# Moving three pieces of VectorE work within the self-attention part of a two-layer transformer kernel

**Profile.** One profiled execution on the slowest core, in us unless ns is written; L12 is line 12 of the kernel. 1 busy time (PEld: TensorE's weight loads), 2 busy tenths in 40 slices (PEclk: granted clock), 3 DMA queues, 4 the chain that ended last, 5 costly groups with the idle time before them and its releaser, 6 DMA issues.

```text
span 1819.8 us, 35363 instructions
## 1 busy us (share of the span) xinstructions
PE 1735.1 (95%) x12177; PEld 1562.9 (86%) x12177; DVE 1271.2 (70%) x3001; ACT 736.8 (40%) x1542; POOL 643.7 (35%) x504
## 2 busy tenths in 40 slices
PE   6799999999999998899999999999999999999998
PEld 5789898898888877889898888889889887888887
DVE  4467677776777676667676666676766687876776
ACT  4344434344443444343433444433334444443443
POOL 0111111111111107544444544444554416655665
PEclk8999999999999998999999999999999999999999
DMA  4001010010110041111111111111111131121100
GB/s 163 8 16 39 27 39 27 26 37 26 32 34 26 30 156 30 41 47 42 45 44 37 46 46 33 45 39 42 46 46 37 41 99 62 35 68 38 35 13 24
DMA packets 102371, 80.41 MB, mean 44 GB/s; under 512 B 9617, under 2 KB 100885, under 8 KB 101781
## 3 DMA queue, kind: packets, MB, share of 16 engines
q1 hardware_dynamic: 102292, 79.41, 15.1%
HBM read 41.62 MB, written 16.78 MB: 32 GB/s over the span
## 4 chain that ended last, share of the span: by engine, by line
PE 82%; DVE 10%; issue 3%; ACT 2%; DMA 1%; POOL 1%; SPq 0%; DVEq 0%; POOLq 0%; ACTq 0%
PE b_proj L509 28%; PE b_out L509 19%; PE b_score L509 18%; PE b_pv L509 10%; PE b_pv L745 3%; PE b_misc L509 2%; DVE keys L1523 2%; DVE U L1286 1%; PE b_misc L587 1%; DVE keys L1509 1%; DVE summed L1435 1%; ACT prob L1056 1%; DMA qT<-in_L_xattn_Wo_dram 1%; DVE qT L1689 1%; ACT k_sq L1022 0%
## 5 line engine op out<-in xcount | busy, mean ns | idle before, releaser
L509 PE MATMUL b_proj<-hT,weights 128*128 128x256 f32 x3456 | 435.7, 286 | 13.2 <-DVE keys L1509 11.5
L509 PEld LDWEIGHTS b_proj<-hT,weights 128*128 128x128 f32 x3456 | 423.2, 193 | 16.2 <-issue 14.1
L509 PE MATMUL b_out<-weights,U 128*128 128x512 f32 (+1 forms) x2048 | 394.7, 346 | 3.3 <-DVE summed L1436 3.3
L509 PEld LDWEIGHTS b_out<-weights,U 128*128 128x128 f32 x2048 | 313.3, 189 | 75.6 <-issue 15.7
L1752 POOL TENSOR_TENSOR prob<-prob,sm 128x512 f32<-128x512 f32 x128 | 141.7, 1128 | 585.9 <-DVE sm L1406 393.5
L509 PEld LDWEIGHTS b_score<-keys,qT 128*128 128x128 f32 x2048 | 248.9, 192 | 4.5
L509 PE MATMUL b_score<-keys,qT 128*128 128x64 f32 (+1 forms) x2048 | 246.5, 274 | 0.0
L1286 DVE TENSOR_TENSOR U<-b_pv,U 128x512 fp32r<-128x512 f32 x256 | 164.4, 683 | 89.7 <-ACT U L959 89.2
L959 ACT ACTIVATE U<-b_pv 128x512 fp32r<-128x512 f32 x256 | 139.9, 595 | 205.1 <-PE b_pv L509 204.2
L959 ACT ACTIVATE qT<-b_proj,norm_w 128x256 f32<-128x256 f32 x256 | 107.5, 471 | 141.0 <-PE b_proj L509 141.0
L509 PE MATMUL b_pv<-PT,V 64*128 64x256 f32 (+1 forms) x1152 | 154.2, 338 | 6.9 <-DVE U L1286 4.0
(11 more groups left out here) (164 smaller groups left out, 2385.0 us busy)
## 6 DMA issues: line engine op xcount, KB each, us to landing
mask_rot<-qT SPq DMA_DIRECT2D x256, 64.0 KB, 2.0
xin<-in_x_dram SPq DMA_DIRECT2D x16, 256.0 KB, 2.8
res<-in_x_dram SPq DMA_DIRECT2D x16, 256.0 KB, 2.8
x_scratch<-summed SPq DMA_DIRECT2D x32, 128.0 KB, 2.0
y_scratch<-ln_out SPq DMA_DIRECT2D x32, 128.0 KB, 2.0
xin<-y_scratch SPq DMA_DIRECT2D x16, 256.0 KB, 2.7
res<-y_scratch SPq DMA_DIRECT2D x16, 256.0 KB, 2.7
mask_rot<-keys SPq DMA_DIRECT2D x64, 64.0 KB, 2.0
```

The costliest lines, as they stand in the source:

```text
L509: return nc.tensor.matmul(dst, lhsT, rhs, start=start, stop=stop, skip_group_check=True)
```

**Starting point.**

| | before |
|---|---|
| median of 3 runs | 1823.05 us (1821.77 to 1826.86) |
| profiled execution, its own time | 1821.77 us |
| its span in the trace | 1819.8 us |
| mean granted TensorE clock | 0.985 |
| PE busy | 1735.1 us (95%) |
| DVE busy | 1271.2 us (70%) |
| ACT busy | 736.8 us (40%) |
| POOL busy | 643.7 us (35%) |
| chain that ended last | PE 82%, DVE 10%, issue 3%, ACT 2% |

**Reference program.**

```python
x = x + xattn(_layernorm(x), ctx_1024, mask, Wq, Wk, Wv, Wo)     # 16 heads of 128
# self-attention, on h = rmsnorm(_layernorm(x), ln1_w)
q = rmsnorm(h @ wq, qnorm_w); k = rmsnorm(h @ wk, knorm_w); v = h @ wv
q, k = rope(q), rope(k)                                           # first 64 of each 128 are rotated
attn = softmax(causal(q @ k.T / sqrt(128)))
x1 = res + (attn @ v) @ wo
# experts
t = rmsnorm(x1, ln2_w)
sig = sigmoid(t @ router_w)
_, topi = top_k(sig + router_bias, 2)                             # combine: normalised sig of the two
gate = einsum('td,edi->tei', t, wg); up = einsum('td,edi->tei', t, wu)
out = x1 + einsum('te,tei,eid->td', combine, silu(gate) * up, wd)
```

**Patch.** Three things in VectorE's stream are placed elsewhere; no instruction is added or taken out.

- In tile 30, `expert_lows(0)` stands right behind the softmax sums of tile 31, ahead of the low parts of tile 30's first half of U; it stood at the tile's end.
- The statistics and the inverse root of expert chunk 0 stand at the end of tile 30; they stood at the end of tile 29.
- In the opening of self-attention, the turns of blocks 3 and 4 of group 0 stand together with those of blocks 1 and 2, ahead of `k_scale`, of V's low parts and of the low part of group 1's rows; they stood behind V's low parts and behind group 1's rows.

```diff
@@ step (VectorE) @@
                 if more:
                     softmax_sum(ph, n + 1, (t + 1) % STEPS)
+                if final and n == TILES - GT:
+                    expert_lows(0)
                 if ph == SELF and there:
...
                 u_low(ph, n, 1)
-                if final and n == TILES - GT - 1:
+                if final and n == TILES - GT:
                     chunk_rms(chunk_statistics(0, 0, 1))
-                if final and n == TILES - GT:
-                    expert_lows(0)
@@ attention (VectorE) @@
                     turn(0, 0, 0, range(1))
                     scales(1, 1, 1)
-                    turn(0, 0, 0, range(1, 3))
+                    turn(0, 0, 0, range(1, ROTS))
                     k_scale(0, 0)
                     v_low(0, 0)
-                    turn(0, 0, 0, range(3, 4))
                     rows_low(ph, 1)
-                    turn(0, 0, 0, range(4, ROTS))
                     h_times_gram(1)
```

**After the run.** Run time went up by 0.74%.

The changed kernel takes 1836.53 us (median of 6 runs, 1835.24 to 1837.13), the kernel before 1822.41 us (six runs). The ratio is 1.0074, with a 95% interval of 1.0061 to 1.0087: it is slower by 14.1 us.

The account below looks back on a forecast made before the run. PE was taken to bound both stretches, with DVE's order deciding when it goes on. Waits of 6.8 + 6.0 = 12.8 us, with a clock allowance 14.5 us, added to 1823.05 gave 1837.5 us, 8 times in 10 between 1830 and 1843.

Parts of the forecast that it names:

- Opening: Opening of self-attention: key scaling waits behind block 4's turn until 722.40 or later; PE starts at about 726.9, 6.8 us later.
- the 1 to 3 us for the clock: Opening and end: longer PE idle times may lower its clock and cost 1 to 3 us more.
- End: Tiles 30 and 31: gate weights' low parts, then statistics, delay ScalarE's scaling; tile 31's probabilities' high part comes 6.0 us later.
- Two terms were too small: Tile 30: gate weights' low parts take 2.47 us, holding PE about 2.1 us; the statistics chain ends at about 1495.8.
- That taking the statistics out of tile 29 gains nothing: Tile 29: chunk 0's statistics and inverse root take 4.3 us where PE was busy with scores, so removing them gains nothing.
- the 1.3 us that the forecast had named: Tile 30: the probabilities' low part comes 1.3 us earlier, which in the not-slower case releases PE earlier.
- The strongest argument for no slowdown: PE's idle times absorb later starts and tile 30's earlier low part releases PE: about 1822 us; chance of same 0.09.
- 12.8 us of waits: Whole change: 6.8 us in the opening plus 6.0 us at the end, before any cost of PE's clock.

**Why the prediction was right, and where its steps missed.**

The prediction was 1837.5 us with a range of 1830 to 1843, slower; the changed kernel takes 1836.53 us against 1822.41. **The main cause: VectorE and ScalarE take their instructions in program order, and the change puts instructions that wait, or that nobody needs yet, ahead of those that TensorE waits for. TensorE waits 7.0 us longer in the opening of self-attention and 4.7 us longer in its last two tiles, and matmuls in those last tiles run 4.3 us slower at a lower clock.** With the opening alone the kernel takes 7.5 us more (ratio 1.0043), with only the gate weights' low parts moved 6.3 us (1.0029), with only the statistics moved 5.7 us (1.0033).

**Opening: 6.8 us were forecast, 7.0 measured at the first scores of self-attention, after two misses that cancelled.** The reasoning was that the key scaling (`k_scale`) now stands behind the turn of block 4 (its multiplication by the cosine), which can't run before the block's swapped copy has come by DMA. That held to 0.1 us: the scaling started at 722.50 us instead of 713.40. The forecast then had V's low parts and the low part of group 1's rows follow without a gap, and TensorE's first matmuls of group 1 start 6.8 us later; they started 7.6 us later (727.63 instead of 720.07). The transposes of the rows, which wait for the scaling, took 1.09 us at a granted clock of 0.50 and not 0.63 as before, so VectorE still waited 0.58 us for ScalarE's copy of them. With matmuls put into TensorE's wait the transposes took 0.63 us again. The 24 matmuls behind then took 3.88 us and not 4.41, which brought the scores to 734.28 instead of 727.24, 7.0 us later. With only block 3's turn put ahead, 0.69 us of work, the first scores came 4.1 us later: the wait of 5.19 us for the copy sets the delay, and not the work. Why the copies come late is in the chain of waits of the changed kernel, which shows GpSimd's use of an earlier copy, the first issue for block 3 on SyncE behind it, the first three of the four issues for block 4, and from the fourth on the time to its landing:

```profile
713.23 1.62 POOL qT L1773
...
714.91 0.59 SPq L395
...
717.53 0.58 SPq L395
...
718.15 0.60 SPq L395
...
718.80 0.60 SPq L395
...
719.44 2.02 DMA mask_rot<-qT
...
721.49 0.04 DVE qT L1499
```

In the kernel a swapped copy may be issued only when GpSimd is done with the copy two blocks earlier (`sp.wait_ge(s["rotated"], ...)`), as the copies share two buffers; SyncE's issues start at 714.91 us, right behind GpSimd. Each small DMA takes SyncE about 0.6 us to issue, four of them make one copy, and 2.02 us pass from the start of the last issue to the landing.

**Slower clock in the opening: a cost was forecast, none was measured in sum.** A part of the 1 to 3 us for the clock was meant for here. The clock was at 0.50 in the kernel before as well, when TensorE came back from its wait there (720 to 725 us), so that loss was in both. The transposes took 0.46 us more and the 24 matmuls of the first keys 0.53 us less; where in the group the clock rose differed from run to run (3.17 us for the same 24 matmuls with the opening alone), and no run here shows why.

**End: 6.0 us were forecast up to tile 31's product of its probabilities with V; 6.8 us were measured** (13.5 later at the product, less 6.7 at the last tile's scores). The order of events was as forecast: in tile 30 the gate weights' low parts hold up U's low part, the statistics of the experts' chunk 0 then end late, ScalarE's scaling of the chunk follows, and only behind it ScalarE writes the probabilities' high part. Two terms were too small. The low parts took 3.17 us and not 2.47, since they now run beside GpSimd's multiplications of the probabilities, which in turn took 3.91 us and not 2.05; where only the statistics were moved, the low parts missed GpSimd and took 2.48 us. And inside the chain the product with V of tile 30 took 1.91 us and not 1.54, at the lower clock. "SBUF — State Buffer" of the Trainium skill (section "Who interferes with whom") says that a VectorE instruction with two SBUF inputs contends with a GpSimd instruction that reads SBUF; the trace agrees, both ran longer in the same stretch.

**Slower clock at the end: 1 to 3 us were forecast for both places together, and the part behind tile 31's product was another 2.2 us.** In the changed kernel the granted clock was 0.68 from 1495 to 1500 and 0.61 from 1510 to 1515 us, between its two levels of 1.2 and 2.4 GHz because the stretches hold both, after TensorE had waited 2.79 us and then 2.30 and 0.83 us. Groups of 16 output matmuls took 4.20 and 5.23 us there and 3.09 and 3.10 us before. With matmuls put into the first wait, at the same waits on VectorE, the clock stayed at 1.00 and the first group took 3.10 us again. (That kernel as a whole still took 1836.64 us, as time was lost in other stretches.) "TensorE: Matmul & The Clock Gate" (the Trainium skill, section "Why this matters for your kernels") advises to leave no long idle gaps between bursts of matmuls, as the clock falls behind them; the filled wait agrees.

**That taking the statistics out of tile 29 gains nothing: held.** Without them the low part of tile 30's probabilities came 1.7 us sooner after the start of the last tile's scores (0.2 us behind it instead of 1.9), more than the 1.3 us that the forecast had named, but TensorE's product of them with V began 3.88 us behind those scores both before and after. TensorE had no wait there to release. From the first scores of self-attention to the last tile's it was 750.97 us before and 750.59 after, and 750.28 with the opening alone, in which the statistics had stayed. The strongest argument for no slowdown, that TensorE's idle times absorb the later starts, did not hold.

**The sum.** 7.0 + 9.05 us lost less 0.4 in the loop and 0.9 in the experts is 14.8 us of the span. The return in the experts was in no step. It does not follow the change (from the first gate matmuls to the end 312.5 us before, 311.6 after, 311.9 with the opening alone, 311.6 with the statistics alone, 312.5 with the low parts alone, 312.4 in the whole change with matmuls added), so it is taken as scatter; its cause was not looked for. Such scatter is also why the three single changes, 7.5, 6.3 and 5.7 us, are not to be added up closely: of the 19.5 us, 2.6 us too many are traced to the end, and the rest is not traced, with each of these numbers uncertain by about 2 us. The forecast had 12.8 us of waits and took 1.7 us for the clock, 14.5 in all. That it came within 0.4 us of the measured 14.1 us is partly luck: the end was forecast too small by more than 1 us, and the 1.3 us that came back in the loop and the experts, in no step of the forecast, made up for it.

**What to carry to other kernels.**

Before moving an instruction forward on an in-order engine, read how long it will wait there and not how long it works: here 0.69 us of work with a wait of 5.19 us for a DMA delayed TensorE by 4.1 us. Put an instruction whose input comes late behind everything that the bottleneck engine needs, and work for a later stage into a place where the bottleneck has queued work of its own, as tile 29 had. When a wait on TensorE grows, add what it may cost in clock, read from matmuls of the same form at both levels, and give that term a wide range: behind waits of 2.8 to 3.7 us the same group of 16 output matmuls took 4.20 to 5.12 us instead of 3.1. Do not add up what two neighbouring changes cost alone: the two parts of the end cost 5.8 and 5.85 us alone and 9.05 together.

**What the runs showed of the hardware that had not been expected.**

- VectorE's two multiply-and-subtract instructions of 128x1024 with both large inputs in SBUF took 3.17 us beside GpSimd's two 128x512 multiplications, and 2.47 us without them; GpSimd's two took 3.91 instead of 2.05 us.
- A wait of 0.66 and one of 0.83 us around eight transposes were followed by a granted clock of 0.71, with the matmul group at 4.07 us, while a single wait of 0.74 us in the kernel before left it at 3.10.
- With 63 matmuls added whose results nothing reads, 40 of them in the opening, a swapped copy 25 us behind the opening's 40 took 3.59 instead of 2.02 us to land, and a wait of TensorE in tile 0 took 6.85 instead of 5.30 us. One packet of the queue that loads instructions was under way during that copy, and in none of the six other kernels; that it was the cause is not shown.
